# Gated cross-attention block: stacks ahead of the store and the next x, earlier rows of maxima, alternating banks for the down projection

**Trace summary.** The page is one execution under the profiler, slowest core; times in us unless marked ns, Lnnn a source line. Parts: engine busy times, 40 slices in busy tenths (PEclk is TensorE's granted clock), DMA queues, the critical chain, the costliest instruction groups (busy, mean ns, idle before and its releaser), DMA issues.

```text
span 556.4 us, 12964 instructions
## 1 busy us (share of the span) xinstructions
PE 452.4 (81%) x4924; PEld 369.1 (66%) x4924; DVE 302.4 (54%) x612; ACT 250.4 (45%) x392; POOL 187.7 (34%) x197
## 2 busy tenths in 40 slices
PE   1783585877998899889989998999899986896776
PEld 0373464665777777777768776877777776665556
DVE  4168649563565566555656565566645643454350
ACT  2440142243673467346734673467346722474270
POOL 5105133203252435242524252435233521152162
PEclk9995588578999999998999999999999988699997
DMA  6610121012110231023103310331022101100101
GB/s 231 225 38 3 52 84 40 21 52 85 24 39 27 74 99 39 25 75 96 42 1 96 95 40 12 84 95 39 22 45 58 38 25 42 35 2 1 39 1 39
DMA packets 32429, 30.30 MB, mean 54 GB/s; under 512 B 6368, under 2 KB 29944, under 8 KB 32384
## 3 DMA queue, kind: packets, MB, share of 16 engines
q1 hardware_dynamic: 32384, 29.69, 18.7%
HBM read 16.80 MB, written 4.21 MB: 38 GB/s over the span
## 4 chain that ended last, share of the span: by engine, by line
PE 52%; issue 22%; DVE 13%; ACT 6%; POOL 5%; DMA 1%; SPq 1%; DVEq 0%; POOLq 0%; ACTq 0%
PE bank_x L474 8%; PE bank_f L638 6%; PE bank_score L571 6%; PE bank_mix L587 5%; PE bank_f L656 5%; PE bank_f L657 5%; PE bank_score L549 4%; PE bank_mix L474 4%; DVE maxima L883 4%; POOL square L994 2%; ACT relu L759 2%; PE bank_mix L594 2%; PE bank_f L641 1%; DVE x_and_norm L921 1%; PE bank_mix L600 1%
## 5 line engine op out<-in xcount | busy, mean ns | idle before, releaser
L994 POOL TENSOR_TENSOR square<-relu 128x512 f32<-128x512 f32 x64 | 73.9, 1156 | 90.9 <-ACT relu L759 88.8
L883 DVE TENSOR_REDUCE maxima<-bank_score 128x8 f32<-128x1024 f32 x64 | 77.8, 1218 | 44.6 <-PE bank_score L549 44.6
L656 PE MATMUL bank_f<-pj_tern,sq_hi 128*128 128x256 f32 x256 | 69.7, 307 | 11.2 <-DVE y L944 8.9
L720 ACT ACTIVATE probs<-bank_score 128x1024 f32<-128x1024 f32 x64 | 62.1, 1023 | 34.1 <-PE bank_score L571 33.8
L938 DVE TENSOR_TENSOR sq_lo<-square,sq_hi 128x512 fp32r<-128x512 f32 x64 | 45.5, 724 | 51.5 <-POOL square L994 51.5
L657 PE MATMUL bank_f<-pj_tern,sq_lo 128*128 128x256 f32 x256 | 66.2, 293 | 0.0
L1000 POOL TENSOR_TENSOR kept<-y,kept 128x256 f32<-128x256 f32 x32 | 23.5, 734 | 119.5 <-DVE y L944 119.5
L656 PEld LDWEIGHTS bank_f<-pj_tern,sq_hi 128*128 128x128 f32 x256 | 51.8, 202 | 14.7 <-DVE y L944 10.8
L549 PE MATMUL bank_score<-k_stack,q_stack 17*128 17x128 f32 x1024 | 42.1, 306 | 15.0 <-issue 15.0
L759 ACT ACTIVATE relu<-bank_f,fc_scale 128x512 f32<-128x512 f32 x64 | 43.7, 683 | 22.3 <-PE bank_f L641 20.6
L657 PEld LDWEIGHTS bank_f<-pj_tern,sq_lo 128*128 128x128 f32 x256 | 51.9, 203 | 0.0
(11 more groups left out here) (122 smaller groups left out, 843.1 us busy)
## 6 DMA issues: line engine op xcount, KB each, us to landing
x_in<-in_x SPq DMA_DIRECT2D x8, 512.0 KB, 5.0
c_in<-in_ctx_t SPq DMA_DIRECT2D x8, 512.0 KB, 4.6
res<-in_x SPq DMA_DIRECT2D x16, 256.0 KB, 2.9
q_stack<-qk SPq DMA_DIRECT2D x128, 32.0 KB, 2.0
k_stack<-qk SPq DMA_DIRECT2D x128, 32.0 KB
out_x<-kept SPq DMA_DIRECT2D x16, 256.0 KB, 2.9
q_stack<-max_rows SPq DMA_DIRECT2D x128, 2.0 KB
fc_in<-in_w_fc_t SPq DMA_DIRECT2D x1, 1024.0 KB, 8.7
```

Of the source, the lines that this page charges most:

```text
L656: pe.matmul(dst, sq_hi[:, u, toks], pj_tern[:, u, :], start=u == 0, stop=False)
L720: act.activation(probs[:, 8 * t:8 * (t + 1), :].rearrange("p h t -> p (h t)"), bank_score[:, 2 * t:2 * t + 2, :].rearrange("p r n -> p (r ...
L883: dve.tensor_reduce(maxima[:, b, 0:HEADS].rearrange("p (j r) -> p r j", r=QUARTERS)[:, 2 * t:2 * t + 2, :], bank_score[:, 2 * t:2 * t + 2, ...
L994: pool.tensor_tensor(square[:, u % 2, :], relu[:, u % 2, :], relu[:, u % 2, :], ALU.mult).then_inc(square_made, 1)
```

**Timings so far.**

| what | value |
|---|---|
| time, median of 3 runs | 559.55 us (554.99 to 561.05) |
| profiled execution, its own time | 558.26 us |
| its span | 556.4 us |
| busy: TensorE matmul / weight load | 452.4 us (81%) / 369.1 us (66%) |
| busy: VectorE / ScalarE / GpSimd | 302.4 us (54%) / 250.4 us (45%) / 187.7 us (34%) |
| chain that ended last | TensorE 52%, issue 22%, VectorE 13%, ScalarE 6% |
| load of x for a group (512 KB), issue to landing, median | 5.0 us |
| TensorE's wait for the row of maxima ahead of Mix, 221 to 278.4 us | 0.7 us in 2 waits |

**Task.**

```python
q, k, v = split(layernorm(x) @ Wq + bq), split(ctx @ Wk + bk), split(ctx @ Wv + bv)
attn = softmax(where(mask, q @ k.T / sqrt(16), -inf))
x = x + tanh(g_xattn) * (merge(attn @ v) @ Wo + bo)
n = layernorm(x)
h = n @ (tern(w_fc) * s_fc).T + gate * (n @ v.T @ fast_b.T @ u.T)     # 256 -> 1024
r = maximum(h, 0)
x = x + tanh(g_ffn) * ((r * r) @ (tern(w_proj) * s_proj).T)           # 1024 -> 256
```

**Change tried.** In block 0 the store of the first pair and the load of the next x come behind the second half of the stacks. Keep on ScalarE, which copies into the buffer that the store reads, moves to a later place in block 1. In blocks 2 and 3 the row of maxima is turned and copied ahead of the relu that stood before it. Down and Gain use bank b % 2.

```diff
-        (-1, "Mix", 3, 0), (-1, "Mix", 3, 1), (-1, "Evict", 3), (-2, "Gain", 1), (-2, "Sum", 1), (-2, "Store", 0),
+        (-1, "Mix", 3, 0), (-1, "Mix", 3, 1), (-1, "Evict", 3), (-2, "Gain", 1), (-2, "Sum", 1),
         (1, "XTurn", 1), (1, "XTHigh", 1), (1, "XTLow", 1), (0, "ResBias", 0),
-        (2, "XLoad"), (0, "StackQ", 1), (0, "StackK", 1),
+        (0, "StackQ", 1), (0, "StackK", 1), (-2, "Store", 0), (2, "XLoad"),
...
-        (0, "Shift", 1), (0, "MaxRow", 1), (0, "ShiftLoad", 1), (0, "Load", 1), (-1, "Keep", 0),
+        (0, "Shift", 1), (0, "MaxRow", 1), (0, "ShiftLoad", 1), (0, "Load", 1),
         (2, "XStats"), (2, "XRstd"),
         (-2, "Down", 3), (-1, "Norm2", 1),
         (0, "Mix", 0, 0), (0, "Mix", 0, 1), (0, "Evict", 0), (-2, "Gain", 3), (-2, "Sum", 3), (-2, "Store", 1),
-        (1, "XProj", 1), (1, "Bias", 1), (2, "CLoad"),
+        (1, "XProj", 1), (1, "Bias", 1), (-1, "Keep", 0), (2, "CLoad"),
...
-        (-1, "Up", 0), (-1, "Relu", 0), (-1, "Square", 0),
-        (0, "Shift", 2), (0, "MaxRow", 2), (0, "ShiftLoad", 2),
+        (-1, "Up", 0),
+        (0, "Shift", 2), (0, "MaxRow", 2), (0, "ShiftLoad", 2), (-1, "Relu", 0), (-1, "Square", 0),
...
-        (-1, "Up", 5), (-1, "Relu", 5), (-1, "Square", 5),
-        (0, "Shift", 3), (0, "MaxRow", 3), (0, "ShiftLoad", 3), (1, "Load", 0), (-1, "SqLow", 4),
+        (-1, "Up", 5),
+        (0, "Shift", 3), (0, "MaxRow", 3), (0, "ShiftLoad", 3), (-1, "Relu", 5), (-1, "Square", 5), (1, "Load", 0), (-1, "SqLow", 4),
...
             def down(g, b):
-                dst = bank_f[:, b // 3, 0:D]
+                dst = bank_f[:, b % 2, 0:D]
                 if b == 0:
                     pe.wait_ge(relu_made, HC * g + HC - 1)
-                elif b < 3:
-                    pe.wait_ge(y_made, SG * g + b)
+                elif b >= 2:
+                    pe.wait_ge(y_made, SG * g + b - 1)
                 elif not last_group(g):
                     pe.wait_ge(nt_lo_made, 2 * (g + 1) + 1)
...
             def gain(g, b):
-                dve.tensor_tensor(y[:, b % 2, :], bank_f[:, b // 3, 0:D], pj_gain[:, :], ALU.mult).then_inc(y_made, 1)
+                dve.tensor_tensor(y[:, b % 2, :], bank_f[:, b % 2, 0:D], pj_gain[:, :], ALU.mult).then_inc(y_made, 1)
```

**Predicted.** TensorE was taken to set the end of each period of about 57.4 us. Changes of +6.6, -8, -2 and some +3 us netted about 0, giving 559 us, 80% range 547 to 570.

**Outcome.** Slower: a run takes 0.91% more time than it did.

| | before | after |
|---|---|---|
| time, median of 20 runs each | 558.74 us (553.58 to 564.82) | 562.11 us (557.58 to 567.74) |
| ratio after / before, 95% interval | | 1.0091 [1.0064, 1.0118] |
| profiled execution, its own time | 558.26 us | 557.58 us |
| its span, mean granted TensorE clock | 556.4 us, 0.917 | 555.6 us, 0.903 |

Either way a change that removes the longest wait of a period brought no gain. The profiled execution of after is the shortest of its 20, so the traces show where time moved, but not the full difference of the medians.

A forecast was written before the change was run, and what follows sets the result against it.

The forecast's parts named there:

- the clock term: Whole kernel: longer TensorE idling may lower its clock, costing some +3 us.
- +6.6: Six periods that load a next x: +1.8 - 0.7 us each, about +6.6 us together.
- -10: Behind the loading periods: -8 us in the two periods without a load, about -2 from the last Downs.
- The mechanism: SyncE queue: stacks start earlier, ending TensorE's 2.3 us score wait; x lands near 250 us, holding VectorE before the normalisation.
- The transposes of x1 about 1.8 us later a period: TensorE in loading periods: normalisation ends near 252.5 us, so transposes, at 250.66 before, start about 1.8 us later.
- The earlier row of maxima, 0.7 us a period: Turning and copying the row of maxima earlier removes up to 0.7 us a period.
- All six loading periods alike, +1.1 us each: Each of six periods loading a next x changes by +1.8 - 0.7 us, about +6.6 us together.
- The end, -8 and -2: Two periods without a load gain about 2.3 + 1.0 + 0.7 us each, -8 us; last Downs give about -2.
- the sum came to about 0: Whole kernel: loading periods +6.6, periods without a load -8, last Downs -2, clock some +3 us; net about 0.
- Down's 1.0 us swallowed: Alternating banks save up to 1.0 us at Down, swallowed in loading periods by the late-x chain ahead of the second Down.
- The strongest way to the faster side, 537 us: Late x lands before VectorE's wait reaches TensorE, all three waits vanish, time 537 us; faster overall given 0.27.

**Why the prediction was wrong.**

The main cause of the outcome: sending the next x behind the stacks let VectorE stand up to 10.4 us in front of x, 45.3 us in six periods, with the normalisation that TensorE needs behind it in its list. With only the load of x put back ahead of the stacks the kernel took 536.61 us against 562.11 (558.26 in a second comparison); with x left late but its statistics moved behind the urgent work it took 538.66.

The forecast was no change, 559 us; the time was 562.11, inside the range, but slower by more than its uncertainty (1.0091 [1.0064, 1.0118]). In the second comparison the same kernel stood at 1.0007 [0.9974, 1.0039].

The step that failed is the clock term, "some +3" for the whole kernel, put without a working. In the traces the same matmuls kept TensorE busy 9.1 us longer in the six periods that load an x (301.66 against 292.52 us, clock 0.90 against 0.93) and 8.0 us shorter behind them (122.22 against 130.19, clock 0.97 against 0.91). The waits were sized better: TensorE was idle 5.2 us longer in the loading periods, where +6.6 was forecast, and 7.2 us less behind them, where -10 was.

- **The mechanism** was foreseen: the wait for the stacks goes and a wait for the late x comes. It was shown by the two kernels above and, from the other side, by the new order with the later Keep alone, which took 565.04 us against 558.61.
- **The transposes of x1 about 1.8 us later a period**: measured from the first row of maxima in groups 2 to 5 they came 1.50, 2.13, 1.57 and 1.72 us later. Right.
- **The earlier row of maxima, 0.7 us a period**: the stretch behind the transposition of the third row of maxima became 0.77 to 0.83 us shorter in those four groups. Right.
- **All six loading periods alike, +1.1 us each**: this failed at the first two. Group 0 lost 5.75 us, because there the late x holds up the first sequence's attention output on VectorE; TensorE's wait for it rose from 6.3 to 9.7 us in that period, and at the transposes of x1 from 0.8 to 2.7. Group 1 gained 1.55 us: its wait of 2.9 us at the scores went and none came at the transposes of x1.
- **The clock in the loading periods**: from the transposes of x1 to the transposition of the third row of maxima groups 2 to 5 lost 2.42, 0.40, 1.37 and 2.23 us, 6.4 together; in group 4 TensorE was busy throughout, 7.79 against 6.42 us, at a granted clock of 0.78 against 1.00. So the six loading periods lost 14.4 us where 6.6 + 3 was forecast. No run changed the clock alone, so what made it fall is read from the order of events.
- **The end, -8 and -2**: group 6 to the end gained 15.2 us in the trace, 7.2 by less idling and 8.0 by faster matmuls, a gain that the forecast has nowhere.
- **That the sum came to about 0 in the traced pair**, 558.26 and 557.58 us, is luck: an error of some 5 us in the loading periods cancels one of 5 us at the end. The 3.4 us between the medians lie in executions that were not profiled, and their cause stays open. What is on record points at the clock term again: those runs had a median granted clock of 0.899 against 0.903 in the profiled one.
- **Down's 1.0 us swallowed**: the rows of maxima and the banks alone took 547.83 us against 558.61. On top of the new order they brought 3 to 7 us (565.04 without them, 562.11 and 558.26 with them), in the traces none of it in the periods that load an x. Swallowed they were there, and more than the banks alone. How the 10.8 us divide between the two was not tried.
- **The strongest way to the faster side, 537 us**, needed x to land in time and all three waits to vanish. The two kernels that take x off that path measured 536.61 and 538.66. That it fits so closely is partly chance: with x put back ahead of the stacks TensorE still waited 7.8 us at the scores, and its busy time fell from 452.4 to 448.3 us, which was not in that reckoning.

**What to carry to other kernels.**

A transfer moved back in a serial issue queue moves its first reader, and an engine that works in order moves all that stands behind that reader: cost a reorder of issues by following each delayed transfer to what its consumer's engine does next, not only to the consumer. Either move the transfer back or move its consumer behind the urgent work; here each turned a kernel of 558 to 562 us into one of 537 to 539. A wait on TensorE can be dearer than its length: against the kernel with x put back, the late x cost 12.1 us of idling and another 6.7 us of busy time, at a clock of 0.90 against 0.92.

**What was not expected of the hardware.**

On SyncE's queue the issue of the next x took 0.39 to 1.36 us in the two kernels, and that of a 32 KB stack transfer mostly 0.59 to 0.66 us, but single ones longer (up to 1.78 in the kernel before): one of the eight query transfers in the chain of after took 1.68 us on SyncE's queue and pushed all behind it by a microsecond. The clock was the other surprise: from 2.0 us behind 2.98 us of TensorE idling, 3.00 us of fully busy work ran at a granted clock of 0.57; and in the last two periods, where the change took waits away, the same matmuls took 8.0 us less. And the same two kernels compared at 1.0091 on one occasion and 1.0007 on another, with intervals that do not touch.
